# Feed-forward block of an audio tower: scores and output products of two examples together in row tiles

## The diff under test

Scores: in every even step two examples are done at once. TensorE writes the causal mask into both score banks (two bf16 products of 375 columns), then come six products with a contraction of 64 rows, alternating between rows 0 to 63 (bank 0) and rows 64 to 127 (bank 1); no zero rows are multiplied. For expert 2 the queries and keys of even examples lie in the lower rows and those of odd examples in the upper rows. Output products: also in even steps, for two examples, into two banks (that of the mixtures and that of the weight transposes); expert 2's part runs in row tiles of 64 rows. ScalarE no longer writes the mask; it writes queries and keys of expert 2 in four smaller pieces. TL's 15 products per group are dealt 2, 6, 2, 5 to the four steps. TensorE's order becomes: z transposes, masks, output biases, scores, outputs, values, mixtures, TL, weight transposes. VectorE takes both maxima together, and adds both outputs in the step of their products.

```diff
--- before.py
+++ after.py
...
     B_ZT, B_TILE, B_V, B_S, B_PT, B_MIX = bank[1], bank[3:5], bank[2], bank[6:8], bank[0], bank[5]
-
-    ZS, ZT, VS, TL, TA, LG, SC, PT, MX, OT, OA = 1, 2, 6, 6, 8, 10, 12, 13, 14, 15, FFN_SKEW
+    B_OUT = (B_MIX, B_PT)
+    PORTIONS = (0, 2, 8, 10, 15)
+
+    ZS, ZT, VS, TL, TA, LG, SC, PT, MX, OT = 1, 2, 6, 6, 8, 10, 12, 13, 14, 15
     N_SET = 8
...
+        def step1(t, j, i):
             b = t - SC
-            if there(b, BATCH):
+            if (j - SC) % 2 == 0 and there(b, BATCH):
                 u, s = (j - SC) % 8 // 4, (j - SC) % 4
-                first = isinstance(b, int) and b < 2
                 if opening(b):
                     pe.wait_ge(att_d["cbd"], BATCH)
                     pe.wait_ge(att_d["off"], NG)
                 if s == 0:
                     pe.wait_ge(a["tile"], 3 * groups(i, j, SC) + 3)
                     pe.wait_ge(d["conv"], 3 * groups(i, j, SC) + 3)
-                if first:
-                    if b == 1:
-                        pe.wait_ge(att_d["rn"], BATCH // 2)
-                    nc.tensor.matmul(B_S[b][0:S, 0:NE * S], identb[0:S, 0:S], causalb[:, :, :].rearrange("p e s -> p (e s)"),
+                if opening(b):
+                    pe.wait_ge(att_d["rn"], BATCH // 2)
+                else:
+                    pe.wait_ge(a["exp"], b)
+                for x in B_S:
+                    nc.tensor.matmul(x[0:S, 0:NE * S], identb[0:S, 0:S], causalb[:, :, :].rearrange("p e s -> p (e s)"),
                                      start=True, stop=False, skip_group_check=True)
-                else:
-                    pe.wait_ge(a["mask"], b - 1)
-                for e, (ql, kr) in enumerate([(q0c[u], k01[u]), (q1[u], k01[u]), (qk2[u], k2[u])]):
-                    last = nc.tensor.matmul(B_S[(j - SC) % 2][0:S, e * S:(e + 1) * S], ql[:, s, :], kr[:, s, :], start=False, stop=(e == NE - 1),
+
+            b = t - OT
+            if (j - OT) % 2 and there(b, BATCH):
+                pe.wait_ge(a["mixT"], pairs(i, j, OT) + 1)
+                pe.wait_ge(a["probT"], t - PT if there(t - PT, BATCH) else BATCH)
+                for odd in range(2):
+                    nc.tensor.matmul(B_OUT[odd][0:S, 0:DIM], onesb[:, 0:S], f_bparts[:, 0:DIM], start=True, stop=False,
+                                     skip_group_check=True)
+            b = t - SC
+            if (j - SC) % 2 == 0 and there(b, BATCH):
+                for n, x, operands in ((0, s, ((q0c, k01), (q1, k01))), (1, s + 1, ((q0c, k01), (q1, k01))),
+                                       (2, s // 2, ((q2, k2), (q2, k2)))):
+                    for w, (q, k) in enumerate(operands):
+                        rows = slice(HD * w, HD * (w + 1))
+                        last = nc.tensor.matmul(B_S[w][0:S, n * S:(n + 1) * S], q[u][rows, x, :], k[u][rows, x, :],
+                                                start=False, stop=(n == 2), skip_group_check=True)
+                last.then_inc(p["score"], 1)
+            b = t - OT
+            if (j - OT) % 2 and there(b, BATCH):
+                x = mixT[(j - OT) % 4 // 2]
+                for odd in range(2):
+                    rows = slice(HD * odd, HD * (odd + 1))
+                    nc.tensor.matmul(B_OUT[odd][0:S, 0:DIM], x[rows, 2, :], f_wp[rows, 1 + odd, :], start=False, stop=False,
+                                     skip_group_check=True)
+                for odd in range(2):
+                    last = nc.tensor.matmul(B_OUT[odd][0:S, 0:DIM], x[:, odd, :], f_wp[:, 0, :], start=False, stop=True,
                                             skip_group_check=True)
-                last.then_inc(p["score"], 1)
-        def step1(t, j, i):
-            b = t - MX
-            if (j - MX) % 2 and there(b, BATCH):
-                if isinstance(b, int) and b == 1:
-                    pe.wait_ge(att_a["rnT"], BATCH)
-                    pe.wait_ge(bv_in, 32)
-                if due(t - OT):
-                    pe.wait_ge(d["out"], t - OT)
-                even, odd = value(j - MX - 1), value(j - MX)
-                pe.wait_ge(a["probT"], b + 1)
-                pe.wait_ge(a["v"], b + 1)
-                for n, x, y in ((0, even, probT[0]), (1, odd, probT[1])):
-                    nc.tensor.matmul(B_MIX[0:HD, n * S:(n + 1) * S], x[:, 0:HD], y[:, 0, :], start=True, stop=True)
-                    nc.tensor.matmul(B_MIX[HD:128, n * S:(n + 1) * S], x[:, HD:128], y[:, 1, :], start=True, stop=True)
-                nc.tensor.matmul(B_MIX[0:HD, 2 * S:3 * S], even[:, 128:DIM], probT[0][:, 2, :], start=True, stop=True)
-                nc.tensor.matmul(B_MIX[HD:128, 2 * S:3 * S], odd[:, 128:DIM], probT[1][:, 2, :], start=True, stop=True)\
-                    .then_inc(p["mix"], 1)
+                last.then_inc(p["out"], 1)
             b = t - VS
             if there(b, BATCH):
                 u, s = (j - VS) % 8 // 4, (j - VS) % 4
@@ -1360,24 +1369,30 @@
                                      start=(k == 0), stop=(k == len(PASSES) - 1), skip_group_check=True)
                 nc.tensor.matmul(B_V[0:S, DIM:DIM + NH], onesb[:, 0:S], f_bparts[:, DIM:DIM + NH], start=False, stop=True,
                                  skip_group_check=True).then_inc(p["v"], 1)
+            b = t - MX
+            if (j - MX) % 2 and there(b, BATCH):
+                if isinstance(b, int) and b == 1:
+                    pe.wait_ge(att_a["rnT"], BATCH)
+                    pe.wait_ge(bv_in, 32)
+                if due(b - 1):
+                    pe.wait_ge(d["out"], b - 1)
+                even, odd = value(j - MX - 1), value(j - MX)
+                pe.wait_ge(a["probT"], b + 1)
+                pe.wait_ge(a["v"], b + 1)
+                for n, x, y in ((0, even, probT[0]), (1, odd, probT[1])):
+                    nc.tensor.matmul(B_MIX[0:HD, n * S:(n + 1) * S], x[:, 0:HD], y[:, 0, :], start=True, stop=True)
+                    nc.tensor.matmul(B_MIX[HD:128, n * S:(n + 1) * S], x[:, HD:128], y[:, 1, :], start=True, stop=True)
+                nc.tensor.matmul(B_MIX[0:HD, 2 * S:3 * S], even[:, 128:DIM], probT[0][:, 2, :], start=True, stop=True)
+                nc.tensor.matmul(B_MIX[HD:128, 2 * S:3 * S], odd[:, 128:DIM], probT[1][:, 2, :], start=True, stop=True)\
+                    .then_inc(p["mix"], 1)
...
-                for q in range(4 * s, min(4 * s + 4, 15)):
+                for q in range(PORTIONS[s], PORTIONS[s + 1]):
...
+            b = t - PT
+            if there(b, BATCH):
+                if opening(b):
+                    pe.wait_ge(att_d["h"], BATCH)
+                if (j - PT) % 2:
+                    pe.wait_ge(a["probT"], b)
+                    if due(b - 1):
+                        pe.wait_ge(d["out"], b - 1)
+                pe.wait_ge(d["prob"], b + 1)
+                for e in range(NE):
+                    last = nc.tensor.transpose(B_PT[0:SP, e * S:(e + 1) * S], prob[(j - PT) % 2][:, e, :], ident[0:S, 0:S])
+                last.then_inc(p["probT"], 1)
...
-                    nc.scalar.activation(qk2[u][:, :, :], src, ACT.Identity, bias=f_bqs[:, 2:3], scale=SCALE)
-                    if isinstance(c, int) and c < 2:
-                        act.wait_ge(g["low"], c + 1)
-                    nc.scalar.activation(k2[u][0:HD, :, :], src[HD:128], ACT.Identity, bias=f_bqk[HD:128, 2:3])\
-                        .then_inc(a["tile"], 1)
+                    for odd, rows in ((0, slice(0, HD)), (1, slice(HD, 128))):
+                        nc.scalar.activation(q2[u][rows, :, :], src[0:HD, odd::2], ACT.Identity, bias=f_bqs[0:HD, 2:3], scale=SCALE)
+                        last = nc.scalar.activation(k2[u][rows, :, :], src[HD:128, odd::2], ACT.Identity, bias=f_bqk[HD:128, 2:3])
+                    last.then_inc(a["tile"], 1)
+            b = t - LG - 2
+            if (j - LG - 2) % 4 == 0 and there(b, BATCH):
+                act.wait_ge(g["shift"], groups(i, j, LG + 2) + 1)
+                nc.scalar.activation(gexp[:, :, :], gexp[:, :, :], ACT.Exp).then_inc(a["gexp"], 1)
+            b = t - SC
+            if there(b, BATCH):
+                u = (j - SC) % 2
+                if u == 0:
+                    act.wait_ge(d["nmax"], b + 2)
+                for e, (w, n) in enumerate(((0, u), (1, u), (u, 2))):
+                    last = nc.scalar.activation(prob[u][:, e, 0:S], B_S[w][0:S, n * S:(n + 1) * S], ACT.Exp, bias=nmax[w][:, n:n + 1],
+                                                accum_out=prob[u][:, e, S:SP])
+                last.then_inc(a["exp"], 1)
+            values(t, j, i)
             b = t - MX
             if (j - MX) % 2 and there(b, BATCH):
                 act.wait_ge(p["mix"], pairs(i, j, MX) + 1)
                 nc.scalar.activation(mixT[(j - MX) % 4 // 2][:, :, :], B_MIX[:, 0:3 * S].rearrange("p (n s) -> p n s", n=3),
                                      ACT.Copy).then_inc(a["mixT"], 1)
...
+            turned(t, j, i)
...
-            b = t - SC
```

(86 more changed lines are left out.)

## What the kernel has to compute

```python
gate = softmax(relu(x @ Wg1 + bg1) @ Wg2 + bg2)
top_w, top_i = top_k(gate, 2); top_w = softmax(top_w)
qk = x @ Wqk + bqk                      # q, k: [64, 125, 3, 64]
for e in range(3):
    qe, ke, ve = q[:, :, e], k[:, :, e], x @ Wv[e] + bv[e]
    if e == 0: qe = conv1d(qe, conv_w, width 3) + conv_b
    if e == 1: ke, ve = with 4 global tokens appended  # masked: causal
    att = softmax(mask(qe @ ke.T / 8))  # causal, 125 x 125
    ys.append(att @ ve)
combined = (stack(ys, 2) * w_e[..., None]).reshape(B, T, 192)
return x + combined @ Wp + bp
```

## Baseline

| | before |
|---|---|
| time, median of 3 runs | 623.48 us |
| profiled execution, own time | 623.15 us |
| its span | 621.4 us |
| TensorE busy | 573.5 us (92%) |
| VectorE busy | 509.9 us (82%) |
| ScalarE busy | 508.1 us (82%) |
| TensorE in the chain that ended last | 64% |

### One profiled run, no edit

The page is one execution under the profiler, slowest core; times in us unless marked ns, Lnnn a source line. Parts: engine busy times, 40 slices in busy tenths (PEclk is TensorE's granted clock), DMA queues, the critical chain, the costliest instruction groups (busy, mean ns, idle before and its releaser), DMA issues.

```text
span 621.4 us, 18542 instructions
## 1 busy us (share of the span) xinstructions
PE 573.5 (92%) x5359; PEld 461.7 (74%) x5359; DVE 509.9 (82%) x1618; ACT 508.1 (82%) x1547; POOL 326.2 (53%) x561
## 2 busy tenths in 40 slices
PE   5998679799999999999999989999999999999985
PEld 2654334577777777777777878888888888888874
DVE  1689878899899999998977788888888888888663
ACT  2889735888888888888889569889888888888883
POOL 2336874877677777777779343333333333333220
PEclk9999856999999999999999999999999999999999
DMA  4530000111111111111111000000000000000011
GB/s 122 122 81 17 5 2 1 14 15 16 14 13 13 13 13 13 13 14 13 13 15 15 12 0 14 26 27 26 28 25 25 23 22 25 25 25 26 26 32 39
DMA packets 71230, 15.24 MB, mean 25 GB/s; under 512 B 61535, under 2 KB 70884, under 8 KB 71176
## 3 DMA queue, kind: packets, MB, share of 16 engines
q1 hardware_dynamic: 70618, 14.49, 11.3%
q10 hardware_dynamic: 558, 0.14, 0.1%
HBM read 5.21 MB, written 6.14 MB: 18 GB/s over the span
## 4 chain that ended last, share of the span: by engine, by line
PE 64%; DVE 8%; ACT 8%; issue 4%; DMA 1%; POOL 1%; SPq 0%; ACTq 0%; DVEq 0%; POOLq 0%
PE bank L989 8%; PE bank L1386 8%; PE bank L1359 5%; PE bank L1331 5%; PE bank L873 5%; PE bank L977 4%; PE bank L1372 4%; PE bank L1400 3%; PE bank L881 3%; PE bank L1401 3%; PE bank L1346 3%; PE bank L933 2%; PE bank L888 2%; PE bank L1310 2%; ACT sq L1046 2%
## 5 line engine op out<-in xcount | busy, mean ns | idle before, releaser
L1187 POOL TENSOR_TENSOR kl<-kf,kh 125x768 f16<-125x768 f32 x64 | 105.2, 1643 | 9.4 <-POOL kh L1181 0.3
L1005 ACT ACTIVATE kf<-bank,ln 125x384 f32<-125x384 f32 x128 | 74.5, 583 | 22.3 <-PE bank L881 22.3
L1181 POOL CAST kh<-kf 125x768 f16<-125x768 f32 x64 | 52.8, 824 | 38.9 <-ACT kf L1005 23.3
L1449 ACT ACTIVATE f_prob<-bank,f_nmax 125x125 f32<-125x125 f32 x192 | 67.5, 362 | 4.6 <-DVE f_nmax L1532 3.9
L1660 POOL TENSOR_TENSOR f_rstd<-f_vare,neg_half 125x1 f32<-125x1 f32 x64 | 37.3, 583 | 64.2 <-DVE f_vare L1536 63.6
L1062 DVE TENSOR_REDUCE mx_all<-bank 125x384 f32 (+1 forms) x128 | 67.5, 549 | 3.7 <-PE bank L873 2.0
L989 PE MATMUL bank<-w_vo,rnT 84*125 84x192 f32 x256 | 58.0, 349 | 10.0 <-ACT rnT L1050 8.5
L1062 DVE TENSOR_REDUCE mxk<-bank 125x6 f32<-125x384 f32 x128 | 65.0, 548 | 1.0 <-PE bank L873 0.8
L989 PEld LDWEIGHTS bank<-w_vo,rnT 84*125 84x125 f32 x256 | 39.6, 187 | 22.8 <-ACT sq L1046 13.3
L873 PE MATMUL bank<-w_q,ysT_all 84*125 84x384 bf16 x128 | 45.0, 357 | 2.5 <-DVE mxk L1062 1.6
L1500 DVE TENSOR_TENSOR h_all<-bank,h_all 125x192 f32 (+1 forms) x64 | 22.7, 354 | 27.9 <-PE bank L1401 27.7
(11 more groups left out here) (244 smaller groups left out, 2107.3 us busy)
## 6 DMA issues: line engine op xcount, KB each, us to landing
out<-h_all SPq DMA_DIRECT2D x64, 93.8 KB
xg<-in_x SPq DMA_DIRECT2D x16, 195.3 KB
cbd<-csqz SPq DMA_DIRECT2D x128, 24.0 KB, 1.9
f_w<-in_f_w SPq DMA_DIRECT2D x1, 304.0 KB
f_w<-in_f_w SPq DMA_DIRECT2D x2, 152.0 KB
wqk_a<-in_wq SPq DMA_DIRECT2D x1, 144.0 KB
wqk_a<-in_wk SPq DMA_DIRECT2D x1, 144.0 KB
wv_a<-in_wv SPq DMA_DIRECT2D x1, 144.0 KB
```

What stands on the lines that cost most here:

```text
L1005: nc.scalar.activation(kf[u % 2][:, half * HALF:(half + 1) * HALF], B_X[half][0:S, 0:HALF], ACT.Exp, bias=ln4[0:S, :]).then_inc(a["ek"], 1)
L1181: nc.gpsimd.tensor_copy(kh[(j - KQ) % 2][0:S, :], kf[(j - KQ) % 2][:, :]).then_inc(g["kh"], 1)
L1187: nc.gpsimd.tensor_tensor(kl[(j - KQ) % 2][0:S, :], kf[(j - KQ) % 2][:, :], kh[(j - KQ) % 2][0:S, :], ALU.subtract).then_inc(g["kl"], 1)
L1449: last = nc.scalar.activation(prob[u][:, e, 0:S], B_S[u][0:S, e * S:(e + 1) * S], ACT.Exp, bias=nmax[u][:, e:e + 1], accum_out=prob[u][:, ...
```

## Measured

Slower: a run takes 1.9% more time than it did.

The changed kernel takes 635.44 us (median of 4 runs, 631.09 to 639.53) against 622.83 us before; the ratio is 1.0189 with a 95% interval of 1.0143 to 1.0235. It is slower by 12.6 us, where 609 us was forecast. The span of the profiled execution is 633.6 us (before: 621.4).

The account below looks back on a forecast made before the run. TensorE was taken as the bound: 0.54 us saved a pair over 32 pairs, 17 us, less 3 us of waits, gives 623.5 - 14 = 609.5, set to 609 us for slack; 80% range 599 to 620.

Parts of the forecast that it names:

- TensorE sets the pace in the feed-forward stretch: Feed-forward stretch: TensorE, busy 138.94 of 140 us, was taken as the limit, with a pair of examples at 8.0 us.
- Row tiles run two at a time: Score products: six products run as three couples, 0.69 us a pair of examples instead of 1.38.
- TensorE saves 0.54 us a pair: TensorE, per pair: scores save 0.35 us, outputs 0.35, entering and leaving tiled stretches costs 0.16; net 0.54.
- the change of mode: TensorE entering and leaving a tiled stretch: 0.08 us before the first mixture, taken as 0.16 us a pair.
- The waits give back 0.1 us a pair: Second output bank, shared with the weight transposes: new waits return 0.1 us a pair, 3 us in all.
- both waits on the shared bank: Outputs wait for ScalarE's eviction of the step before, weight transposes for both residual additions; together 0.1 us a pair.
- slack from the later transposes: TensorE's later transposes get more slack, which moved the forecast from 609.5 to 609 us.
- VectorE needs 6.88 us a pair: VectorE in the feed-forward stretch: needs 3.44 us a step, 6.88 a pair, below the forecast pair of about 7.55.
- The ramp and the drain share the saving in part: Start and end of the pipeline: they gain only part of the saving; no separate size given.
- The other side: Slower kernel: row tiles do not overlap, TensorE's time grows 0.5 us a pair, 16 us, to 639 us; slower by over 1%: 0.08.

## Looking back

### Why the prediction was wrong

**The cause of the outcome.** TensorE's products did become shorter, and the change still lost 12.6 us (622.83 to 635.44), because it tied the engines together more tightly: in the loop by two waits that took back all that TensorE saved (0.44 us a pair), and in the drain by a bank that two stages share, with TensorE's clock at half speed there. With two moves that change no arithmetic (weight transposes ahead of the query and key products in odd steps, GpSimd's gate product behind its power operation) the kernel took 621.8 us, ratio 0.9984 (0.9952 to 1.0016), as fast as before the change. The loop was then 6.9 us faster than before (177.1 against 184.0 us from the fifth to the 51st example), while the drain still took 5.2 us more (29.0 against 23.8 us from the 59th example to the end). Alone the moves gave 628.2 and 628.9 us. With TensorE's clock kept up in the drain as well it took 618.6 us. A bank of its own for the second output in the last steps alone brought the changed kernel to 627.0 us.

**TensorE sets the pace in the feed-forward stretch: right before the change, not after it.** Before, TensorE is busy in 138.94 of 140 us. After, half of the pairs of examples wait for the output bank, and the other half for VectorE. With the first wait removed alone, pairs of 8.09 us fell to 7.73 and those of 7.97 stayed; with the second removed alone, those of 7.97 fell to 7.69 and those of 8.09 went to 8.01; with both removed they are 7.45 and 7.73, and TensorE is busy in 53.01 of 53.01 us again.

**Row tiles run two at a time: right.** The couples start 0.01 us apart. The Trainium skill, "TensorEngine Tiling (Array Packing)", section "Tiling Modes", says that different tiles can run in parallel and that a change of mode drains the engine; the trace fits both: couples run together, and the changes of mode cost time (0.31 us a pair, measured next).

**TensorE saves 0.54 us a pair: the right mechanism, the size off by 0.10.** Averaged from start to start over seven pairs, scores and outputs took 1.32 + 1.52 = 2.84 us before; after, masks 0.32 (without their wait), biases 0.28, scores 0.76 and outputs 0.42 + 0.62, together 2.40. That is 0.44. The mis-sized term is the change of mode, put at 0.16: the biases just ahead of the row tiles take 0.28 instead of 0.16, the first couple 0.21 where later ones take 0.11, and 0.09 is lost behind the last couple, in sum 0.31 (read from the spread of the starts, not isolated by a run).

**The waits give back 0.1 us a pair: this is the step that failed.** They gave back about 0.5, all of the saving, and a pair went from 7.96 to 8.02 us. The forecast had named both waits on the shared bank, and it expected slack from the later transposes. It did not add up when each side is ready: the weight transposes were the last thing in TensorE's odd step and the biases nearly the first in the even one, so that ScalarE's eviction of 0.48 us lay open between them, with 0.54 us of z transposes and masks to cover it and its latency; 0.29 us was waited. With the two moves a pair takes 7.57 us, where 7.55 had been forecast; that the two agree so closely is partly luck, since the saving was 0.10 smaller and what was left of waits 0.05 smaller than forecast, from a pair of 7.96 and not 8.0 us.

**VectorE needs 6.88 us a pair, so it is out of the way: wrong.** That was its busy time in the kernel before (6.93 over seven pairs without a loop return). In the changed kernel it is busy for 53.26 us in seven pairs, 7.61 a pair, more than the 7.55 that was forecast for the whole. Its new order brought the mixing weight (125 x 3) of nearly every fourth example under GpSimd's gate product, where it takes 0.72 instead of 0.16 us; before, that happened once, 0.91 us at the start. The Trainium skill, "SBUF — State Buffer", section "SBUF: two separate sides", says that a VectorE operation with two SBUF inputs and a GpSimd operation that reads SBUF share a port pair as an exclusive lock, so that the loser waits for the whole instruction. The trace agrees: the product is held until 503.21 us, GpSimd's ends at 503.19, and with GpSimd's moved the longest of the 64 products takes 0.165 us. Without that hold-up, with both moves, VectorE is busy for 7.28 of 7.57 us a pair; where the other 0.35 us over the kernel before come from was not taken apart, and whether VectorE or TensorE, which then has no gap, sets the 7.57 us stays open.

**The ramp and the drain share the saving in part: wrong in sign.** From the 59th example to the end 23.8 us became 29.0. In the drain the scores, transposes, mixtures and outputs of a pair form one chain, and the shared bank adds two waits to it; besides, TensorE's granted clock fell to 0.50 for the last output products. With idle products that kept it at 1.00 the stretch took 25.3 us, so that 3.7 of the 5.2 us lost belong to the clock. With a bank of its own for the second output it took 22.5 us, and there the clock stayed at 1.00 as well; it fell in the drain of all four profiled kernels that kept the shared bank and had no idle products. At the start, 2.4 us were lost from the first to the fifth example. There the clock was 0.57 from 376 to 380 us, and 10.03 us passed from the third to the fifth; in the kernel with the idle products, whose opening is the same, it was 8.51. From the first to the fifth example that kernel took 16.0 us where the change took 17.5, so 1.5 of the 2.4 us belong to the clock in this one execution. With the two moves the stretch took 15.2 us, about as long as before (15.1).

**The other side was right for another reason.** The forecast's way to a slower kernel was that row tiles do not overlap, at 639 us. They overlap; that 635.4 us came near it is luck.

### What to carry to other kernels

When a product is shortened by giving its output a bank that another stage uses, write down for one period when that bank is written, emptied and written again, on every engine, before counting the saving; a reordering that lets the eviction run under other work can be worth as much as the saved products. An engine's busy time in the old kernel is no floor for the new one: look at what a new order runs beside an operation of GpSimd. The drain of a pipeline has no other work to hide a new dependency, so sum it separately.

### What the hardware showed unexpectedly

A VectorE product of three elements per partition was held for 0.56 us by a GpSimd product on other tiles, and GpSimd's took 1.09 instead of 0.96 us. One stretch of row-tiled products cost about 0.31 us in changes of mode, on the way in and out. TensorE's clock fell to half in the drain at 618.7 us, when from 608 us on it had been busy for 2.6 to 2.9 of 4 us and had never paused for longer than 0.76 us; it stayed full with 2.7 and 2.8 of 4 us where the second output had a bank of its own, and with 2.25 and 1.83 in the kernel before. What tips it was not settled here.
